# Eight places for gathered rows in place of fourteen, in a recommendation tower

### Which function is being tuned?

```python
e = jnp.stack([tbl_0[ids[:, 0]], tbl_1[ids[:, 1]], ..., tbl_31[ids[:, 31]]], axis=1)   # 512 x 32 x 256
dots = jnp.einsum('bnd,bmd->bnm', e, e)
z = dots[:, iu, ju]                                  # strictly upper triangle, 496 values
h = jnp.concatenate([z, dense_ctx], axis=1)          # 512 x 512
h = jnp.maximum(h @ W_top1 + b_top1, 0.0)            # 512 x 512
h = jnp.maximum(h @ W_top2 + b_top2, 0.0)            # 512 x 256
y = h @ W_top3                                       # 512 x 1
```

### Which lines change?

`rows` has 8 places in place of 14. The gathers whose places were freed by fills 18 and later also wait for the last lookup, and those freed by fills 20 and later for the first half of the first products; all the older waits stay.

```diff
-ROWS = 14
+ROWS = 8
...
+PAUSED_FOR_LOOKUPS, PAUSED_FOR_PRODUCTS = 18, 20
...
                     e = next(e for e in range(f) if fill_gathers(f)[-1] - ROWS in fill_gathers(e))
                     pool.wait_ge(transposed, e + 1)
+                    if e >= PAUSED_FOR_LOOKUPS:
+
+                        pool.wait_ge(chunk_used, LOOKED_UP * CHUNKS)
+                    if e >= PAUSED_FOR_PRODUCTS:
+
+                        pool.wait_ge(dots_half_done, 1)
                     if e >= EARLY:
 
                         pool.wait_ge(dots_half_done, round_of(e) + 2)
```

### What did one profiled run look like?

The page is one execution under the profiler, slowest core; times in us unless marked ns, Lnnn a source line. Parts: engine busy times, 40 slices in busy tenths (PEclk is TensorE's granted clock), DMA queues, the critical chain, the costliest instruction groups (busy, mean ns, idle before and its releaser), DMA issues.

```text
span 159.0 us, 4618 instructions
## 1 busy us (share of the span) xinstructions
PE 144.5 (91%) x1878; PEld 126.1 (79%) x1878; DVE 91.0 (57%) x288; ACT 73.8 (46%) x179; POOL 103.7 (65%) x110
## 2 busy tenths in 40 slices
PE   6999999998999997898689979899899696999994
PEld 6888888886888877797678969599699495997883
DVE  3799887757557024999537954708536341653500
ACT  3346787492875526583422525413353503462411
POOL 1587777778778777777777777777777777710000
PEclk9999999999999999999999999999999999999998
DMA  4899988787656658444433334333344333320000
GB/s 120 239 313 358 375 288 258 255 253 224 176 152 231 200 198 258 144 112 109 122 107 99 105 107 119 116 98 105 99 120 121 107 101 103 105 69 1 6 4 1
DMA packets 11518, 24.15 MB, mean 152 GB/s; under 512 B 3061, under 2 KB 3537, under 8 KB 11498
## 3 DMA queue, kind: packets, MB, share of 16 engines
q0 software_dynamic: 4992, 13.64, 28.8%
q1 hardware_dynamic: 6362, 9.97, 19.8%
q10 hardware_dynamic: 144, 0.26, 0.6%
HBM read 23.74 MB, written 0.00 MB: 149 GB/s over the span
## 4 chain that ended last, share of the span: by engine, by line
PE 53%; POOL 19%; DMA 16%; issue 9%; DVE 1%; SPq 0%; ACT 0%; POOLq 0%
POOL rows L387 19%; PE bank L606 18%; DMA rows<-table,row_ids 15%; PE bank L656 10%; PE xt_ps L626 9%; PE bank L662 6%; PE xt_ps L760 3%; PE bank L726 2%; PE xt_ps L733 2%; PE bank L698 2%; DMA pairs<-pairs 1%; PE bank L740 1%; SPq L349 0%; PE xt_ps L740 0%; DVE pairs L434 0%
## 5 line engine op out<-in xcount | busy, mean ns | idle before, releaser
L387 POOL DMA_INDIRECT rows<-table,row_ids x104 | 103.0, 990 | 35.1 <-issue 26.5
L505 ACT COPY xt<-xt_ps 128x512 f32<-128x512 f32 (+1 forms) x45 | 23.2, 551 | 47.0 <-PE xt_ps L626 46.5
L626 PE MATMUL xt_ps<-ident,rows 128*128 128x128 f32 x208 | 30.7, 281 | 9.1 <-DMA rows<-table,row_ids 9.0
L656 PE MATMUL bank<-xt 128*64 128x64 f32 x1024 | 33.7, 224 | 1.4 <-ACT xt L514 1.0
L656 PEld LDWEIGHTS bank<-xt 128*64 128x64 f32 x1024 | 31.5, 138 | 4.0 <-issue 1.5
L626 PEld LDWEIGHTS xt_ps<-ident,rows 128*128 128x128 f32 x208 | 22.5, 140 | 14.8 <-issue 6.8
L438 DVE COPY pairs<-bank 32x48 f32<-32x48 f32 x138 | 27.8, 201 | 2.2
L606 PE MATMUL bank<-one_hot,high 128*128 128x512 f32 x96 | 27.2, 407 | 0.0
L406 DVE TENSOR_SCALAR one_hot<-small_ids_sb,first_sb 128x512 fp32r<-128x512 int32 x48 | 22.2, 495 | 8.6 <-PE bank L606 8.6
L606 PE MATMUL bank<-one_hot,low 128*128 128x512 f32 x96 | 25.8, 391 | 0.0
L417 DVE COPY xt<-xt_ps 128x512 f32<-128x512 f32 (+1 forms) x14 | 8.3, 596 | 29.2 <-PE xt_ps L626 29.1
(11 more groups left out here) (39 smaller groups left out, 57.0 us busy)
## 6 DMA issues: line engine op xcount, KB each, us to landing
small_sb<-small_tables SPq DMA_DIRECT2D x23, 256.0 KB, 5.3
rows<-table,row_ids POOLq DMA_INDIRECT x104, 2.9
w_sb<-w SPq DMA_DIRECT2D x6, 256.0 KB
small_ids_sb<-small_ids SPq DMA_DIRECT2D x5, 256.0 KB, 6.4
w_sb<-w SPq DMA_DIRECT2D x1, 512.0 KB
small_ids_sb<-small_ids ACTq DMA_DIRECT2D x1, 256.0 KB, 3.8
small_sb<-small_tables SPq DMA_DIRECT2D x2, 128.0 KB, 3.7
ids_sb<-ids SPq DMA_DIRECT2D x1, 100.0 KB, 3.4
```

What stands on the lines that cost most here:

```text
L387: nc.gpsimd.indirect_dma_start(rows[:, i % ROWS, :], None, table, bass.IndirectOffsetOnAxis(ap=row_ids[:, i:i + 1], axis=0)).then_inc(gath ...
L505: nc.scalar.copy(*fill_parts(f)).then_inc(xt_act, 1)
L626: last = nc.tensor.transpose(to, rows[:, i % ROWS, c * P:(c + 1) * P], ident[:])
L656: done = nc.tensor.matmul(dots_ps[n % 2][quads, g, :], x, x, start=(c == 0), stop=(c == DC - 1))
```

### How long did it take before?

| | before |
|---|---|
| median of 3 runs | 162.01 us (161.75 to 162.47) |
| profiled execution | 160.83 us, its span 159.0 us |
| TensorE busy | 144.5 us (91%) |
| GpSimd busy | 103.7 us (65%) |
| VectorE busy | 91.0 us (57%) |
| ScalarE busy | 73.8 us (46%) |
| DMA, software queue of the gathers | 13.64 MB, 28.8% of 16 engines |
| TensorE waits for gathered rows | 9.0 us |

### What happened to the run time?

Change in run time: +25.6%.

| | before | changed |
|---|---|---|
| median of 10 runs | 161.59 us (159.76 to 162.47) | 204.64 us (200.95 to 210.04) |
| ratio to before | | 1.256 (95% interval 1.246 to 1.267) |
| profiled execution, its span | 160.83 us, 159.0 us | 202.5 us, 200.4 us |
| mean granted TensorE clock | 0.995 | 0.914 |
| TensorE busy | 144.5 us | 161.0 us |

The kernel became 43.1 us slower by the medians.

What follows compares the result with a forecast made beforehand. Before, GpSimd's gathers set the pace at 1.25 us each; with 8 places the older wait for the next round's products binds. About 2 us lost by the first round, 20.5 by the last fill: 162.0 + 20.5, about 183 us, range 176 to 190.

Steps and rivals of the forecast that it cites:

- The main cause: In gathers: the older wait now binds; a place freed in round r waits for half of round r+1's products.
- the two new waits cost nothing: In gathers: fill 18 comes after the last lookup anyway, and the older wait already covers the first products; cost nothing.
- the prediction's walk through the rounds: In the rounds: TensorE behind by 2 us at the first round, 9 after round 8, 20.5 at the last fill.
- 20.5 - 2 = 18.5 us: Before the tail: TensorE 20.5 us behind at the last fill, 2 us of it already at the first round.
- 4 x 1.25 + 2.9 = 7.9 us from release to landing: In a round of 6 gathers followed by another: four issued after the release, making rounds of some 11 to 12 us.
- The lookups: Before the rounds: bursts of 5 or 6 gathers every 7 us just fit; about 2 us lost.
- Late landings could add some: At gather landings: up to 6.8 us are seen against 2.9 us taken; could add some time, no size given.
- The tail: After the last fill is done: unchanged, so nothing added.
- The strongest way to the other side: In gathers: landing needs only three places, fills free evenly, GpSimd stays saturated, 162 us; within 0.5% was given 2%.

### Why was the prediction right in direction and too small in size?

The prediction was 183 us, from 176 to 190; measured were 204.6 us. Slower was given 97%.

**The main cause, which was named rightly.** With 8 places, gathers wait for the older condition that a place freed in one round is used again only when half of the next round's products are done. With 14 places that condition was always met early. Shown: with 8 places and that wait taken out the kernel took 166.8 us in place of 204.6, and GpSimd's idle time that ended at the products fell from 43.5 to 0.3 us. With the wait kept and 11 places it also took 166.8 us. So this wait together with 8 places is the main cause of the measured time: it holds 37.8 of the 43.1 us, the fall of the clock that comes with it included.

**That the two new waits cost nothing** was right: added alone, with 14 places, they gave 161.1 us against 161.0; taken out with 8 places, they gave 206.4 us against 204.6, no gain.

**The step that failed first: the prediction's walk through the rounds took every TensorE piece at its duration before the change.** It had TensorE wait for rows round after round, rounds of 11 to 12 us where the gathers need 7.5, and still counted layer 1, the products and the transposes at full clock. After such waits the granted clock fell, to 0.67 in the worst stretch of 15 us and 0.914 over the span, and 18 products of layer 1 took up to 4.2 us in place of 2.2. Dummy products that filled the waits brought the clock to 0.989 and the time from 204.6 to 193.0 us: 11.6 us by the medians, 8.7 us by the profiled spans. From the first products to the last half of them the changed kernel took 187.15 - 64.56 = 122.6 us and the one with the dummies 178.69 - 67.20 = 111.5 us, so the clock is worth 11.1 us there. It was a term missing from the sum. The slow piece also stands ahead of the products that release the next gathers, so it delays the supply.

**The second: the start of GpSimd after a release was put at nothing.** The walk let the first gather start the moment the half of the products ended. The chain shows 0.79 us between them, 0.72 of them in one row in which GpSimd waits for nothing that the profile shows, and GpSimd stops like this at the start of each round from round 5 on. The kernel with the dummy products had 10 waits of GpSimd for products, so this comes to 7 to 8 us. Its 111.5 us for the rounds stand against 146.03 - 60.49 = 85.5 us before, a loss of 26.0 us at nearly full clock; the prediction had 20.5 - 2 = 18.5 us for it. An estimate by the durations of the trace (TensorE's pieces at full clock, 1.25 us a gather, 2.9 us to landing), walked through all rounds again, gives a loss of 18 us with each released gather starting at its release and 26 us with it starting 0.79 us later. No run removed the restart by itself, so its share is worked out and not shown.

The example "4 x 1.25 + 2.9 = 7.9 us from release to landing" is off in two ways that hardly touch the sum: between four gathers lie three steps of 1.25 us, which with 0.79 us of restart gives 7.4 us, and no two rounds of 6 gathers follow one another. The longest case in the trace is the round of 7 gathers behind one of 6: five gathers after the release, from 162.72 us to the last landing at 171.31 us, 8.6 us.

**The lookups** were given 2 us. By the timeline the first products start 4.1 us later than before in the changed kernel, in the kernel with the wait taken out 3.3 us. Late landings end the waits there, where 2.9 us had been taken (4.37 us ahead of 36.0 us in the chain of the changed kernel, 4.57 us twice in the kernel with the wait taken out), and the clock dips for a short time at 30 us (0.86 between 25 and 37 us in both; four products of a lookup took 1.91 us in place of 1.07 in the changed kernel). "Late landings could add some" was the right direction.

**The tail** was taken as unchanged, rightly: from the last half of the products to the end of the span 159.0 - 146.0 = 13.0 us before and 200.4 - 187.2 = 13.2 us after.

**The strongest way to the other side**, that three places in flight suffice so GpSimd stays saturated, did not happen; with the fills alone freeing the places the kernel took 166.8 us, 5 us above the 162 us that this argument gives.

The parts of the 41.4 us by which the profiled span grew: 4.1 us in the lookups, 11.1 us in the rounds for the clock, 26.0 us in the rounds at nearly full clock, of which 7 to 8 us are the restarts by the estimate above, and 0.2 us in the tail. The division of the rounds assumes that the parts add.

### What carries over to other kernels?

The depth of a ring is counted against what frees a place, not against the latency of the transfer alone: when places are freed by a later phase, it has to hold the bursts of two phases, and the loss need not grow in proportion to the places that are short (here 11 places cost 5.5 us, 8 cost 43). Ask first whether that later condition protects anything: without it 8 places cost 5.8 us. When a walk through the schedule puts idle time into TensorE again and again, price its work there at both clocks, and ask what the slower work holds back. When the engine that issues the transfers stops at a wait, read from a trace how long it takes to start again, and count that for each stop.

### What did the runs show of the hardware?

- TensorE's mean granted clock was 0.67 in the stretch from 161 to 176 us of the changed kernel, where five waits for rows of 0.50 to 2.16 us had one gather's transposes between them; no wait for rows in that kernel was longer than 2.6 us. In the kernel before, one wait of 1.65 us ahead of 18 products of layer 1 left them at 2.19 us.
- GpSimd started an indirect DMA about 0.8 us after the product that released it, 0.72 us of it in one `issue` row, in the changed kernel and in that without the two new waits, against a gap of 0.30 us between gathers that waited for nothing. Where the fills released a gather the gap was smaller (0.26 us at 18.96 us of the changed kernel's chain). Why the two differ was not tested.
- Dummy work on TensorE in idle time bought 9 to 12 us (span 191.7 us against 200.4, median 193.0 against 204.6): of the two kernels with 8 places and all waits, the one with 27.5 us more work on TensorE is the faster.
